# Cross-attention and a routed expert block on one core: product and norm steps change engines, longer distances, earlier gathers, f16 lists

### What does this kernel compute?

```
def attention(q, k, v):                 # 64 batches of 128 rows x 256
    score = einsum('bci,bcj->bij', k, q) / sqrt(256)
    score = softmax(score, axis=0)      # over the 64 batches
    return einsum('bci,bij->bcj', v, score)

x = x + attention(layernorm(x), ctx, ctx)
# experts: 8192 tokens of 256, 8 experts, hidden 512, the best 2 of 8 per token
h = layernorm(x)
probs, idx = softmax(top_2(h @ router_w))
x = x + sum over the 2 chosen e of probs[e] * (gelu(h @ w1[e] + b1[e]) @ w2[e] + b2[e])
```

### What was edited?

In the scores stage the loops are written out, the copy to SBUF trails by two pairs instead of one and the maximum by five instead of three. In the attention stage GpSimd multiplies all 512 columns and takes only the reciprocal root, ahead of the product in its step; VectorE gives up its part of the product and takes the two small norm steps. The lists are f16: the list holds the row within a batch, ScalarE copies it, and the batch number is added by a second set of matmuls; the counts are taken two steps earlier and the last chunk's router weights later. In the expert stage twelve row buffers replace six, gathers run nine groups ahead of the adding DMA instead of four, and 14 matmuls without a use follow the index matmuls.

```diff
-LANES = 6
+LANES = 12
+AHEAD = 9
-        L_MAX = 3
-        L_KEEP = 1
+        L_MAX = 5
+        L_KEEP = 2
+        L_SHIFT = 3
...
 # GpSimd, attention
-            pool.wait_ge(e_recip, 1)
+            pool.wait_ge(e_recip, 2)
             for step in range(PAIRS + L_PV):
+                if step >= L_PV:
+                    m, r = step - L_PV, (step - L_PV) % RING
+                    pool.wait_ge(a_veps, m + 1)
+                    pool.tensor_tensor(rstd[:, r, :], veps[:, r, :], neg_half[:], ALU.pow).then_inc(a_rstd, 1)
                 if step < PAIRS:
                     m = step
-                    pool.tensor_tensor(slot2(m * 2, 0, PROD_POOL), slot2(m * 2, 0, PROD_POOL),
-                                       ssum[:, 0:PROD_POOL].unsqueeze(1).to_broadcast([P, 2, PROD_POOL]), ALU.mult).then_inc(a_probp, 1)
-                if step >= L_PV:
-                    norm(a_mean, step - L_PV, (step - L_PV) % RING, a_pstep, a_norm)
+                    pool.tensor_tensor(slot2(m * 2, 0, 2 * DIM), slot2(m * 2, 0, 2 * DIM),
+                                       ssum.unsqueeze(1).to_broadcast([P, 2, 2 * DIM]), ALU.mult).then_inc(a_prob, 1)
...
 # GpSimd, experts
-            for step in range(GROUPS + L_G2):
+            for step in range(GROUPS + AHEAD):
                 if step < GROUPS:
                     after(pool, x_sum, step - LANES + 1)
                     gather(step)
-                if step >= L_G2:
-                    g = step - L_G2
+                if step >= AHEAD:
+                    g = step - AHEAD
                     pool.wait_ge(x_sum, g + 1)
                     if g > 0:
                         pool.wait_ge(x_out[(g - 1) % Y_RING], 32 * ((g - 1) // Y_RING + 1))
...
 # TensorE, row indices
+            for word, at, ready, source in ((0, 0, r_turnedh, turned), (1, 256, r_upper, upper)):
+                for e in range(EXPERTS):
+                    pe.wait_ge(ready, e // 4 + 1)
+                    mm = pe.matmul(psum[:, INDEX_BANK, at:at + TILES], source[:, e * P:(e + 1) * P], tile_hot[:, e, :],
+                                   start=(word == 0 and e == 0), stop=(word == 1 and e == EXPERTS - 1))
             mm.then_inc(r_whole, 1)
+            for _ in range(14):
+                pe.matmul(psum[:, COUNT_BANK, :], ones16[:], act_warm[:, 0:512], start=True, stop=True)
...
 # VectorE, attention: order of a step after the change
+                    dve.tensor_tensor(slot2(m * 2, X2, DIM), psum[...], a_x[...], ALU.add).then_inc(a_x2, 1)
+                if 0 <= step - L_SHIFT < PAIRS:
+                    m, r4 = step - L_SHIFT, (step - L_SHIFT) % RING
+                    dve.wait_ge(a_rstd, m + 1)
+                    dve.scalar_tensor_tensor(shift[:, r4, :], mv[:, r4, :, 0], -1.0, rstd[:, r4, :], ALU.mult, ALU.mult).then_inc(a_norm, 1)
...
+                        last = dve.max(top[...], psum[...])
...
+                        last = dve.bn_stats(stats[:, r4, j, :], slot(m * 2 + j, X2, DIM))
...
+                        last = dve.bn_aggr(mv[:, r4, j, :], stats[:, r4, j, :])
...
+                    dve.wait_ge(a_mean, m + 1)
+                    dve.tensor_scalar(veps[:, r4, :], mv[:, r4, :, 1], LN_EPS, None, ALU.add).then_inc(a_veps, 1)
...
-                    dve.tensor_tensor(slot2(m * 2, PROD_POOL, 2 * DIM - PROD_POOL), slot2(m * 2, PROD_POOL, 2 * DIM - PROD_POOL),
-                                      ssum[:, PROD_POOL:].unsqueeze(1).to_broadcast([P, 2, 2 * DIM - PROD_POOL]), ALU.mult).then_inc(a_probv, 1)
...
 # lists: VectorE before, ScalarE after
-                for q in parts_at(step, 3):
-                    keep_list(q)
+                    act.activation(kept[:, :, :, b0:b0 + nb], psum[...], ACT.Copy).then_inc(r_kept, 1)
```

More of the change, by code:

```diff
@@ L148, in xattn_ffn @@
         iota_g = sb("iota_g", [1, GROUPS])
-        first_token = sb("first_token", [P, BATCH])
-        own = sb("own", [P, 4])
+        own = sb("own", [P, 6])
+        batch_i, batch_of = own[:, 4:5].bitcast(I32), own[:, 5:6]
         one_up, one_down, trash = own[:, 0:1], own[:, 1:2], own[:, 2:4]
@@ L209, in xattn_ffn @@
         a_ctx_in = sems("a_ctx_in", 3)
-        a_probv = sem("a_probv")
-        a_probp = sem("a_probp")
+        a_prob = sem("a_prob")
         a_pv = sem("a_pv")
@@ L215, in xattn_ffn @@
         a_mean = sem("a_mean")
-        a_pstep = sem("a_pstep")
+        a_veps = sem("a_veps")
+        a_rstd = sem("a_rstd")
         a_norm = sem("a_norm")
@@ L250, in xattn_ffn @@
         r_count = sem("r_count")
+        r_from = sem("r_from")
+        r_upper = sem("r_upper")
         r_tile = sem("r_tile")
@@ L296, in xattn_ffn @@
         marks = take(2 * ROUNDS * NB * EXPERTS // 2).bitcast(F16)
-        base_of = take(NB * 2 * EXPERTS)
         count_i = take(EXPERTS).bitcast(I32)
         blocks, ends, ends_half, base = (take(EXPERTS) for _ in range(4))
-        column = take(EXPERTS)
+        column = take(EXPERTS // 2).bitcast(F16)
         past = take(GROUPS * EXPERTS, 1)
@@ L304, in xattn_ffn @@
         assert taken[0] <= 6 * 2 * ROW
-        kept = take(EXPERTS * 2 * BATCH).rearrange("p (e w b) -> p e w b", e=EXPERTS, w=2)
+        kept = take(EXPERTS * BATCH).bitcast(F16).rearrange("p (e w b) -> p e w b", e=EXPERTS, w=2)
         tile_from = take(EXPERTS * BATCH).bitcast(F16).rearrange("p (e w b) -> p e w b", e=EXPERTS, w=2)
         assert taken[0] <= 8 * 2 * ROW
-        turned = take(EXPERTS * P).rearrange("p (e l) -> p e l", e=EXPERTS)
-        iota_t = take(TILES)
-        tile_hot = take(EXPERTS * TILES).rearrange("p (e t) -> p e t", e=EXPERTS)
+        turned, upper = (take(EXPERTS * P // 2).bitcast(F16) for _ in range(2))
+        iota_t = take(TILES // 2).bitcast(F16)
+        found = take(TILES)
+        tile_hot = take(EXPERTS * TILES // 2).bitcast(F16).rearrange("p (e t) -> p e t", e=EXPERTS)
         free = take(TILES)
@@ L318, in xattn_ffn @@
         assert taken[0] <= BATCH * ROW
-        POS_BANK, LIST_BANK, COUNT_BANK, TURN_BANK, INDEX_BANK = 0, 1, 3, 4, 7
+        POS_BANK, LIST_BANK, COUNT_BANK, TURN_BANK, INDEX_BANK, FROM_BANK = 0, 1, 3, 4, 7, 2
+        act_warm = lane_no.rearrange("p l b -> p (l b)")
         START_AT = 256
@@ L391, in load_scores @@
                     sp.dma_start(ctx_ring[:, 2 * r:2 * r + 2, :], pair_of(ctx, m * 2)).then_inc(m_ctx_in[r], 16)
-            pipeline(sp, PAIRS, RING, 2 * RING, L_CTX, load_scores)
+            for step in range(PAIRS + L_CTX):
+                load_scores(0, step, 0)
             def load_weights(i, k, n):
@@ L449, in norm @@
             def norm(ready, m, r, steps, done):
-                wait_apart(pool, ready, m + 1)
+                pool.wait_ge(ready, m + 1)
                 pool.tensor_scalar(veps[:, r, :], mv[:, r, :, 1], LN_EPS, None, ALU.add).then_inc(steps, 1)
@@ L456, in norm @@
                 pool.tensor_tensor(shift[:, r, :], minus[:, r, :], rstd[:, r, :], ALU.mult).then_inc(done, 1)
-            pipeline(pool, PAIRS, RING, RING, 0, lambda i, k, n: norm(m_mean, i + k, k % RING, m_pstep, m_norm))
+            for m in range(PAIRS):
+                after(pool, m_q, 2 * (m - RING + 1))
+                norm(m_mean, m, m % RING, m_pstep, m_norm)
             pool.memset(ones16[:], 1.0)
@@ L464, in _ @@
             pool.iota(iota_g[:], [[GROUP, GROUPS]], base=0, channel_multiplier=0, allow_small_or_imprecise_dtypes=True)
-            pool.iota(first_token[:], [[ROWS, BATCH]], base=0, channel_multiplier=0, allow_small_or_imprecise_dtypes=True)
+            pool.iota(batch_i, [[1, 1]], base=0, channel_multiplier=1)
             pool.iota(trash, [[P, SUB]], base=TOKENS + 1, channel_multiplier=1, allow_small_or_imprecise_dtypes=True)
@@ L526, in scores @@
                 mm.then_inc(m_score, 1)
-            pipeline(pe, PAIRS, RING, RING, 0, scores)
+            for step in range(PAIRS):
+                scores(0, step, 0)
             def sum_up(i, k, n):
@@ L556, in positions, with count_blocks @@
                 pe.matmul(at.rearrange("p (b e) -> p b e", e=EXPERTS), ones16[:], earlier.unsqueeze(1).to_broadcast([P, nb, EXPERTS]), start=False, stop=True).then_inc(r_pos, 1)
+            def count_blocks():
+                end = len(PARTS)
+                pe.wait_ge(r_carry, end)
+                pe.matmul(psum[:, COUNT_BANK, 0:8], ones16[:], carry[:, end % 2 * 8:end % 2 * 8 + 8], start=True, stop=True).then_inc(r_count, 1)
+                pe.wait_ge(r_place, end)
+                for e in range(EXPERTS):
+                    mm = pe.matmul(psum[:, FROM_BANK, e:e + 1], tile_from[:, e, :, :].rearrange("p w b -> p (w b)"), ident16[:, 0:1], start=True, stop=True)
+                mm.then_inc(r_from, 1)
             def list_tokens(q):
@@ L592, in _ @@
                     pe.wait_ge(a_ctx_in[m % 3], 16 * (m // 3 + 1))
-                    pe.wait_ge(a_probv, m + 1)
-                    pe.wait_ge(a_probp, m + 1)
+                    pe.wait_ge(a_prob, m + 1)
                     after(pe, a_x2, m - 1)
@@ L602, in _ @@
```

(129 more changed lines are left out.)

### What does the profiler show before the change?

How to read it: one execution, slowest core, us unless ns; L and a number is a source line. 1 busy time by engine, 2 the same in 40 slices (tenths; PEclk the granted TensorE clock), 3 DMA queues, 4 the chain that set the end, 5 groups by cost and what they waited for, 6 DMA issues and landing times. The chain is left out here.

```text
span 850.3 us, 19507 instructions
## 1 busy us (share of the span) xinstructions
PE 690.9 (81%) x5235; PEld 555.8 (65%) x5236; DVE 539.7 (63%) x1395; ACT 382.3 (45%) x667; POOL 545.3 (64%) x592
## 2 busy tenths in 40 slices
PE   5777699788887784898888888888888888888890
PEld 4555344477776673697777777777777777777670
DVE  4777899799999985466555555555555555555541
ACT  4777799245553332444333333433443333333330
POOL 4555100498885521477777787777788777778754
PEclk9999899999996855799999999999999999999996
DMA  6666255469885561244444444444444444444443
GB/s 199 198 197 192 92 152 152 143 189 281 256 259 183 157 189 30 64 79 77 76 77 78 77 80 75 79 77 76 75 77 79 76 76 77 78 77 80 79 58 37
DMA packets 82038, 98.89 MB, mean 116 GB/s; under 512 B 17168, under 2 KB 60944, under 8 KB 81872
## 3 DMA queue, kind: packets, MB, share of 16 engines
q0 software_dynamic: 27264, 37.82, 27.6%
q1 hardware_dynamic: 54736, 60.60, 23.7%
HBM read 62.21 MB, written 36.18 MB: 116 GB/s over the span
## 5 line engine op out<-in xcount | busy, mean ns | idle before, releaser
L497 POOL DMA_INDIRECT out_x<-slots x142 | 247.0, 1739 | 76.7 <-issue 53.5
L1001 ACT ACTIVATE work<-psum,b1T 128x256 f32<-128x256 f32 x284 | 119.2, 471 | 270.8 <-PE psum L636 270.8
L659 PE MATMUL psum<-weights_high,slots 128*128 x1136 | 190.5, 273 | 23.2 <-DVE slots L900 12.3
L636 PE MATMUL psum<-work,weights_high 128*128 128x256 f16 x1136 | 192.3, 275 | 2.9 <-ACT work L1009 2.9
L491 POOL DMA_INDIRECT slots<-rows,slots x142 | 142.4, 1003 | 68.9 <-issue 43.0
L905 DVE TENSOR_SCALAR slots<-slots 128x256 f32 x142 | 44.1, 353 | 189.5 <-DMA out_x<-slots 187.5
L636 PE MATMUL psum<-work,weights_low 128*128 128x256 f16 x568 | 155.9, 274 | 0.0
L659 PE MATMUL psum<-weights_low,slots 128*128 x568 | 154.8, 273 | 0.0
L659 PEld LDWEIGHTS psum<-weights_high,slots 128*128 128x128 f16 x1136 | 105.3, 98 | 45.4 <-issue 33.7
L636 PEld LDWEIGHTS psum<-work,weights_high 128*128 x1136 | 111.7, 99 | 16.9 <-issue 3.5
L900 DVE TENSOR_TENSOR slots<-work,slots 128x512 f16<-128x512 f32 x142 | 98.3, 692 | 4.9
(11 more groups left out here) (122 smaller groups left out, 957.4 us busy)
## 6 DMA issues: line engine op xcount, KB each, us to landing
slots<-in_x SPq DMA_DIRECT2D x32, 256.0 KB, 2.9
work<-in_ctx SPq DMA_DIRECT2D x32, 256.0 KB, 2.9
work<-in_weights SPq DMA_DIRECT2D x32, 256.0 KB, 2.7
work<-in_ctxT SPq DMA_DIRECT2D x32, 256.0 KB, 3.3
work<-in_x SPq DMA_DIRECT2D x32, 256.0 KB, 3.1
out_x<-slots SPq DMA_DIRECT2D x32, 256.0 KB, 3.5
rows<-slots SPq DMA_DIRECT2D x32, 256.0 KB, 4.0
slots<-rows,slots POOLq DMA_INDIRECT x142, 2.8
```

The source lines that it names most:

```text
L497: pool.indirect_dma_start(out, bass.IndirectOffsetOnAxis(ap=index[:, g * SUB + s:g * SUB + s + 1], axis=0), y_buf[g % Y_RING][:, s * DIM:( ...
L636: mm = pe.matmul(h, w1T[pw][:, f, c, bass.ds(e * P, P)], xT[r2][:, (px * HC + c) * GROUP:(px * HC + c + 1) * GROUP], start=(c == 0 and px ...
L659: mm = pe.matmul(y, act16[r2][pa][:, f * GROUP + s * P:f * GROUP + (s + 1) * P], w2T[pw][:, f, bass.ds(e * DIM, DIM)], start=(f == 0 and p ...
L1001: last = act.activation(act32[r2][:, f * GROUP:(f + 1) * GROUP], psum[:, 2 + 2 * r2 + f // 2, (f % 2) * GROUP:(f % 2 + 1) * GROUP], ACT.Ge ...
```

### How long did it take before?

| | |
|---|---|
| time, median of 3 runs | 852.11 us (851.35 to 855.3) |
| time of the profiled execution | 852.14 us, span 850.3 us |
| busy: TensorE, VectorE, ScalarE, GpSimd | 690.9, 539.7, 382.3, 545.3 us |
| GpSimd, indirect DMA that gathers (L491) | 142 issues, 1003 ns each |
| GpSimd, indirect DMA that adds to the output (L497) | 142 issues, 1739 ns each |
| mean granted TensorE clock | 0.942 of full |

### What was expected?

It took waits to bound the scores stage, nearly full GpSimd and VectorE and a two-step loop the attention stage, serial adding DMAs the expert stage. Terms -10 + 5 + 3 - 5 - 2 + 2 = -7 us gave 845 us, range 832 to 858.

### Faster or slower?

The kernel now needs 0.89% more time.

The changed kernel takes 862.29 us (median of 11 runs, 858.69 to 864.66), the kernel before 854.75 us beside it (11 runs): a ratio of 1.0089, 95% interval 1.0064 to 1.0114, a small loss but clear of the noise. The profiled execution has a span of 859.9 us against 850.3 us.

What follows compares the result with a forecast made beforehand.

Steps and rivals of the forecast that it cites:

- a loop over two steps: Attention stage: VectorE's work, root and product, matmuls and hand-overs form a loop of 8.3 us, about 4.1 us a step.
- three small steps: Attention-stage loop: small VectorE steps that raise its 1.9 us, from the add of x to the aggregate, to about 2.6 us.
- The start and the first twenty-odd steps: Attention stage: the first twenty steps get some 5 us slower and the start 3 us.
- The strongest way to the other side: Attention loop costs 4.6 us in all 32 steps, scores stage wins only 5 us: about 866 us; slower given 0.22.
- longer distances: Scores stage: fewer waits bring a pair from 2.67 us to about 2.35 us, 10 us less.
- the list steps: Attention-stage steps with list work, taken as limited by VectorE, win 5 us.
- The two us less in the indices: Row indices, before the first gather: some 2 us won.
- 2 us won back: Expert stage: after the first adding DMA comes 4 us later, perhaps 2 us are regained at the end.

### Why was the prediction wrong?

The forecast was a gain of some 7 us, to 845 us; the kernel became 7.5 us slower (862.29 us against 854.75 us). The main cause is one small instruction in the wrong place: the shift of the norm, which moved to VectorE and reads two tensors of SBUF, is held until GpSimd's now longer product ends, up to 2.28 us instead of 0.15 us, with the statistics of the same step behind it. The way from the reciprocal sum to the first gather (attention stage, lists and indices) grew from 177.4 to 205.6 us. With that instruction moved to the end of VectorE's step, the work unchanged, the kernel took 845.27 us, 17.0 us less. That this is the forecast figure is chance: the scores stage had won twice what was forecast, and the attention stage and lists still cost 11.9 us instead of 1 us.

**The attention stage, where the prediction failed.** It summed a loop over two steps: about 2.6 us of VectorE's work ("with three small steps more"), 3.3 us of root and product, 2.0 us of matmuls and the hand-overs, 8.3 us or 4.1 us a step, some 5 us slower in all against 3.85 us. The loop was real. With the shift out of the way a step took 4.18 us; with the root then put behind the product as well, which cuts the loop, it took 3.73 us and the kernel 837.55 us. What failed is the term for the three small steps, some 0.7 us of the 2.6 us, priced as if VectorE and GpSimd did not touch: one of them, the shift, alone took 0.98 us in the mean of all 32 pairs and up to 2.28 us. It also turned a loop over two steps into one over a single step: product (2.34 us), released shift, statistics and variance (1.5 us), root (1.06 us) and the next product, 4.9 us. The start and the first twenty-odd steps, forecast at 3 and 5 us slower, became 22.0 us slower. The trace of before had the sign: VectorE's part of the product, two SBUF inputs, took between 0.52 and 1.89 us, the longer where GpSimd's ran beside it:

```profile
L835 DVE TENSOR_TENSOR slots<-slots,smax x32: 524/640/1885, 159.7 to 297.1; 128x384 f32<-128x384 f32 x32
```

**The warning that was given.** The strongest way to the other side was named as this stage, with 4.6 us a step and only 5 us won in the scores stage, 866 us. The stage was right and the step size close (4.88 us), but the reason given was the length of the loop, not the held instruction, and the scores stage won four times as much; that 866 us lies near the measured 862.29 us is partly luck. The chance given to slower was 0.22.

**The scores stage.** That longer distances would remove waits was right; the size was not. It was put at 10 us (2.35 us a pair), and 21.6 us came (1.9 us a pair). The busy time of VectorE and ScalarE was 2.0 us a pair in the trace of before, and with the waits gone they ran at that, full; the 0.35 us added for remaining gaps did not exist. With the distances of the copy and the maximum set back alone the kernel took 882.77 us in one run and a pair 2.5 us.

**The lists and the indices.** Five us less in the list steps were forecast, with no reason but that VectorE limits them. They became 8.5 us slower (72.2 us against 63.7 us), the second term that failed: GpSimd's larger product now also holds VectorE's list work, where an add of eight columns took up to 2.30 us instead of 0.17 us. With the product and norm steps put back as before and all else changed, the list steps took 63.4 us, so the f16 lists by themselves won nothing there. With the larger product kept, but the shift moved and the root put behind the product, they still took 69.1 us. The two us less in the indices came as forecast (27.7 us against 29.8 us).

**The expert stage.** Right in mechanism and nearly in size: the adding DMAs are a serial chain (486.2 us before, 484.8 us after), earlier gathers do not shorten it, and ten more gathers ahead of it start it later. Forecast was +4 us with 2 us won back, measured +4.3 us and -1.4 us; the latter is within what the same chain varied by in other runs, 484.2 to 489.6 us. With the gathers four groups ahead again the kernel took 857.24 us, 5.1 us less than with nine.

What stays open: the share of the written-out loops in the scores stage, some 2 us, rests on one run; no run changed the list steps alone, each stretch within a kernel is read from one execution, and other splits of the product between the two engines were not tried.

### What carries over to other kernels?

When work moves from VectorE to GpSimd, look at which small VectorE instructions then run beside it and read two SBUF tensors: in such a place an instruction of 0.15 us can last as long as GpSimd's, and what stands behind it in program order pays. Put it behind the instructions that others wait for, before asking whether the move itself pays; here the move paid nothing even then, as the larger product still held VectorE's work in the list steps. Where all engines have idle time at every step, count the bare busy time a step of the fullest one as what longer distances can reach.

### What did the runs show of the hardware that had not been expected?

- The price of being held does not go by the size of the instruction: two elements a partition took 2,283 ns at most, while an add of 512 elements with one input in PSUM stayed between 676 and 693 ns beside the same products.
- Which instruction is held goes by the order. As the shift moved, it was never held (147 to 156 ns), and the variance step before it, 146 to 170 ns until then, took up to 1,390 ns.
- GpSimd is held in turn: its root of two elements took 0.69 us alone, and 1.06 to 1.13 us where VectorE's subtraction of the f16 halves had begun 0.09 to 0.17 us before it.
